# The inverse y transform of a Fourier mixer moved out of the spectral loop into the expert mix

## The chip, the core and the metric

The kernel runs on one core of a Trainium2 chip. The time is the device time of one execution in microseconds (us), taken as the median of several runs; the runs of the kernel before gave 1691.97 us (1688.64 to 1692.4). All data are float32. TensorE (PE) multiplies matrices, PEld is its weight load, ScalarE (ACT) evaluates functions and copies, VectorE (DVE) does elementwise work, GpSimd (POOL) computes a few powers and issues the stores to the scratch tensor, SyncE (SP) issues the loads and the stores of the output.

## The reference, cut to what matters

The input x is 8 images (batches) of 64 channels, 192 rows (y) and 192 columns (x).

```
h   = group_norm(x) ; xf = rfft2(h)                  # ortho
xm  = xf[:, :32, :32]                                # 32 y modes, 32 x modes kept
o1  = gelu(block_matmul(xm, w1) + b1)                # complex, 4 blocks of 16 channels
o2  = block_matmul(o1, w2) + b2
h   = irfft2(o2 in the 32 x 32 corner) + h + x       # residual
f   = gelu(conv1x1(group_norm(h), fe_w))             # features
gate = softmax(top4(gate_net(mean(f))) / 2)          # 4 of 16 experts per batch
out = h + sum_s gelu(conv1x1(f, shared_s)) / 2 + sum_k gate_k * gelu(conv1x1(f, expert_k))
```

The kernel writes the transforms as matrix products with cosines and sines; only the 32 x 32 corner is ever computed. The second group norm's mean and variance are worked out from the modes, so that no pass over the pixels is needed for them.

## The kernel before, in words

There are two phases, each with its program written out engine by engine. Every engine runs its own program in order and waits on semaphores.

**The spectral phase.** A batch is read as 8 tiles (`tile(q)`, loads at L345, 4 slots). `f1` (L425) is the forward y transform of a tile, ACT copies it out (`t_out`, L633), `turn` (L435) transposes it, ACT copies again (`turned_out`, L641), DVE sums the squares (`squares`, L800). A slot is free for the next load when f1 and the squares of its tile are done. `modes(b)` then takes the whole batch: the forward x transform (L456, called f2 in this text), transposes to channels (L467), the statistics, the two block products (L482, L487), transposes back (L499), and the inverse y transform (L525) in 6 stages of 64 rows; ACT copies each stage to a staging buffer (L672) and POOL stores it to the scratch tensor `g_scratch` (L750, 12 DMAs a batch, 3.1 MB). The tiles of batch b+1 stand between the steps of `modes(b)`; the loop runs 7 times, and `modes(7)` follows alone. Each batch's g comes back into `g_all` by 4 DMAs of 768 KB (L357).

**The mix.** A batch's pixels are 9 steps of 2048 columns in a ring of 10, and 18 units (v) of half a step. A unit is: `srows` (L548), the inverse x transform of g; DVE's image (L919), h = alpha * x + that; `fe` (L560), the feature convolution, and ACT's feature GELU (L689). After them stand 54 blocks a batch: 18 of the shared convolutions, then 36 of the four experts. A block m is two convolutions (L586, `conv(m, 0)` and `conv(m, 1)`, each in its own pair of PSUM banks), two GELUs (L698) into one of three y buffers, and one add on DVE (L931). A convolution waits for the GELU that frees its banks. The units of the next batch are laid behind blocks by `block_before`: one unit behind every second block from block 26 on, to block 6 of the next batch; units of batch 0 go two to a block at the start, the first six ahead of the mix. In blocks 11 to 15 a small gate network runs (L603 to L616 on PE, L711 to L717 on ACT, L761 a power on POOL), which chooses the experts.

The x of the next batch's first step is loaded (L352) once the experts are chosen, and its g at the same place.

## Time and profile before

| what | value |
|---|---|
| median of 3 runs | 1691.97 us (1688.64 to 1692.4) |
| profiled execution: its own time, its span | 1695.73 us, 1694.0 us |
| PE busy | 1509.3 us (89%) |
| DVE busy | 1448.8 us (86%) |
| ACT busy | 1301.4 us (77%) |
| POOL busy | 144.4 us (9%) |
| DMA | 282.08 MB, mean 167 GB/s |
| chain that ended last | PE 56%, ACT 22%, issue 10%, DMA 4%, POOL 4%, DVE 3% |

The span falls in four stretches: reading the first batch (to f2 of batch 0 at 64.24 us), the spectral loop (f2 of batch 1 at 116.82 us to f2 of batch 7 at 412.38 us, 49.26 us a batch), the last modes and the start of the mix, and the mix, whose batches follow each other at 148.81 us. A batch's place in the mix is told here by POOL's power of the gate (L761), once in each batch: 546.33 us in batch 0, 695.15 us in batch 1, and 1588.04 us in batch 7.

### The profile page before, as it was taken

What the parts mean: (1) busy time and instruction counts of PE and PEld (TensorE: products, weight loads), DVE (VectorE), ACT (ScalarE), POOL (GpSimd) and SP (SyncE); (2) the same over time, 40 slices, a digit from 0 to 9 for tenths busy, and PEclk for the clock granted to TensorE, in tenths of its full rate; (3) what the DMA queues carried; (4) which work ended last, traced back from release to release, by engine and by line L of the source; (5) the groups of instructions that cost most, each with busy time, mean ns of one, the idle gap of its engine ahead of it and who ended that gap; (6) DMA issues with size and microseconds to landing.
All of it is one profiled execution on the core that took longest, in us unless ns stands there. A gap on an engine that the chain in (4) does not pass through costs nothing.

```text
span 1694.0 us, 40240 instructions
## 1 busy us (share of the span) xinstructions
PE 1509.3 (89%) x16336; PEld 595.1 (35%) x16336; DVE 1448.8 (86%) x1522; ACT 1301.4 (77%) x1463; POOL 144.4 (9%) x156
## 2 busy tenths in 40 slices
PE   4899999998677899899989989998998999899896
PEld 2444544444232233233323323332332333233211
DVE  3577676675356999999999999999999999999998
ACT  1355555555256899989989998998999899899997
POOL 2020222222200000100000010000001000100100
PEclk8899999999799999999999999999999999999998
DMA  9999999986960776387277628727762873776034
GB/s 216 204 236 237 254 269 263 274 244 141 254 139 1 184 189 155 73 205 182 69 178 188 162 64 204 181 80 171 187 169 59 204 178 88 161 188 179 5 100 124
DMA packets 92524, 282.08 MB, mean 167 GB/s; under 512 B 13737, under 2 KB 14049, under 8 KB 90337
## 3 DMA queue, kind: packets, MB, share of 16 engines
q1 hardware_dynamic: 83744, 252.92, 61.0%
q0 software_dynamic: 8640, 27.17, 5.6%
q8 instruction: 104, 1.70, 0.4%
q14 instruction: 36, 0.29, 0.1%
HBM read 179.39 MB, written 100.66 MB: 165 GB/s over the span
## 4 chain that ended last, share of the span: by engine, by line
PE 56%; ACT 22%; issue 10%; DMA 4%; POOL 4%; DVE 3%; SPq 1%; POOLq 0%; DVEq 0%; ACTq 0%; PEldq 0%
PE ps L586 32%; ACT y_buf L698 19%; PE ps L548 7%; PE ps L560 6%; PE ps L425 4%; DMA big_h<-x 3%; PE ps L435 3%; POOL g_scratch L750 2%; POOL gt L761 1%; ACT big_f L689 1%; PE ps L482 1%; PE ps L499 1%; PE ps L487 1%; PE ps L525 1%; DVE big_h L931 1%
## 5 line engine op out<-in xcount | busy, mean ns | idle before, releaser
L698 ACT ACTIVATE y_buf<-ps,w_sel 128x1024 f32<-128x1024 f32 x576 | 623.7, 1113 | 68.6 <-PE ps L586 68.6
L931 DVE SCALAR_TENSOR_TENSOR big_h<-y_buf,gate,big_h 128x2048 f32<-128x2048 f32 x288 | 662.4, 2344 | 1.0
L586 PE MATMUL ps<-big_f,w_sel 64*64 64x512 f32 x4608 | 599.5, 606 | 50.6 <-ACT y_buf L698 50.4
L698 ACT ACTIVATE y_buf<-ps,w_cols 128x1024 f32<-128x1024 f32 x288 | 313.0, 1113 | 45.9 <-PE ps L586 45.2
L931 DVE SCALAR_TENSOR_TENSOR big_h<-y_buf,big_h 128x2048 f32<-128x2048 f32 x144 | 326.0, 2286 | 14.7 <-ACT y_buf L698 12.4
L586 PE MATMUL ps<-big_f,w_sh 64*64 64x512 f32 x2304 | 305.6, 607 | 33.7 <-ACT y_buf L698 33.7
L586 PEld LDWEIGHTS ps<-big_f,w_sel 64*64 64x64 f32 x4608 | 136.0, 132 | 422.2 <-ACT y_buf L698 310.8
L919 DVE SCALAR_TENSOR_TENSOR big_h<-big_h,alpha,ps 128x1024 f32<-128x1024 f32 x144 | 183.3, 1273 | 40.1 <-PE ps L548 35.8
L800 DVE CUSTOM_DVE_ANT_0 big_h<-big_h 128x576 f32<-128x576 f32 x256 | 177.9, 754 | 41.2 <-DMA big_h<-x 36.2
L689 ACT ACTIVATE big_f<-ps,febias 128x1024 f32<-128x1024 f32 x144 | 159.4, 1107 | 20.0 <-PE ps L560 20.0
L548 PEld LDWEIGHTS ps<-c_ix,g_all 64*64 64x64 f32 x3840 | 135.8, 134 | 95.7 <-issue 70.1
L425 PE MATMUL ps<-big_h,c_by 64*64 64x384 f32 x1536 | 143.2, 504 | 28.8 <-DMA big_h<-x 28.8
L548 PE MATMUL ps<-c_ix,g_all 64*64 64x192 f32 (+2 forms) x3840 | 154.0, 293 | 13.9 <-DVE big_h L919 12.8
L560 PE MATMUL ps<-big_h,fe_b 64*64 64x512 f32 x1152 | 151.8, 593 | 9.8 <-ACT big_f L689 9.8
L633 ACT ACTIVATE big_f<-ps 128x768 f32<-128x768 f32 x64 | 52.0, 812 | 128.9 <-PE ps L425 128.9
L586 PEld LDWEIGHTS ps<-big_f,w_sh 64*64 64x64 f32 x2304 | 78.9, 133 | 191.3 <-issue 190.3
L761 POOL TENSOR_TENSOR gt<-twos,gt 128x1 f32<-128x1 f32 x8 | 20.2, 2521 | 1064.6 <-DVE gt L941 1064.6
L425 PEld LDWEIGHTS ps<-big_h,c_by 64*64 64x64 f32 x1536 | 56.5, 136 | 95.7 <-issue 87.5
L641 ACT ACTIVATE big_f<-ps 96x512 f32<-96x512 f32 x128 | 69.0, 588 | 21.3 <-PE ps L435 20.7
L435 PE MATMUL ps<-c_eye,big_f 128*96 128x128 f32 x512 | 71.3, 284 | 9.2 <-ACT big_f L641 9.2
L560 PEld LDWEIGHTS ps<-big_h,fe_b 64*64 64x64 f32 x1152 | 45.9, 133 | 85.9 <-issue 82.2
L750 POOL DMA_DIRECT2D g_scratch<-g_all x84 | 69.0, 829 | 60.2 <-issue 31.5
(137 smaller groups left out, 692.4 us busy)
## 6 DMA issues: line engine op xcount, KB each, us to landing
big_h<-x SPq DMA_DIRECT2D x128, 576.0 KB, 9.9
big_h<-x SPq DMA_DIRECT2D x144, 512.0 KB, 7.9
out<-big_h SPq DMA_DIRECT2D x144, 512.0 KB, 5.8
g_all<-g_scratch SPq DMA_DIRECT2D x32, 768.0 KB, 11.7
g_scratch<-g_all POOLq DMA_DIRECT2D x84, 256.0 KB, 8.2
g_scratch<-big_h POOLq DMA_DIRECT2D x12, 256.0 KB, 9.5
w_sel<-p_experts SPq DMA_DIRECT2D x32, 32.5 KB, 1.8
y_buf<-k_ws POOLq DMA_DIRECT2D x1, 512.0 KB, 10.9
```

Source lines behind the costliest of these rows:

```text
L425: i = mm(ps[to, k, 0:2 * W], con["by"][rows, r * KR:(r + 1) * KR], xt[s][rows, u, :, r, :], start=(r == 0), stop=(r == YR - 1))
L435: i = nc.tensor.transpose(ps[0:HH, 2 + xc, c * P:(c + 1) * P], t_sb[q % 2][:, c, xc * HH:(xc + 1) * HH], con["eye"][:, :])
L548: i = mm(ps[to, 4 + q, at:at + width], g_all[k, p * QROW + y, :], con["ix"][k, x:x + width], start=True, stop=True)
L560: i = mm(ps[to, 6 + p, :], fe_b[k, :], h_q[k, q, pair_cols(b, v)], start=True, stop=True)
L586: i = mm(ps[to, 2 * c + q, :], w[rows, :], big_f[rows, v * PAIR + p * BANK:v * PAIR + (p + 1) * BANK], start=True, stop=True)
L641: i = a(dst, src, ACT.Copy)
L689: a(big_f[:, v * PAIR:(v + 1) * PAIR].rearrange("p (a n) -> p a n", a=2), ps[:, 6:8, :], ACT.Gelu, bias=febias[:, b:b + 1], accum_out=gf_p ...
L698: a(y_buf[m % YBUFS][:, :, c, :], ps[:, 2 * c:2 * c + 2, :], ACT.Gelu, bias=bias).then_inc(s_gelu, 1)
L750: pool.dma_start(g_dram[bass.ds(b, 1), ri * MODES + m:ri * MODES + m + 16, y:y + GY].rearrange("b m y c -> (b y) m c"), source[rows, g].re ...
L800: i = v.tensor_tensor_reduce(out=sq[q % 2][:, c, :], in0=xv, in1=xv, scale=1.0, scalar=0.0, op0=MUL, op1=ADD, accum_out=sq_cg[:, n:n + 1])
L919: stt(hv, hv, alpha[:, b:b + 1], ps[:, 4:6, :], MUL, ADD).then_inc(s_h, 1)
L931: stt(hv, y_buf[m % YBUFS].rearrange("p q j n -> p q (j n)"), 0.5 if i < SBLOCKS else gate[:, k:k + 1], hv, MUL, ADD)\
```

## The change

The inverse y transform leaves `modes(b)`. ACT copies the modes out twice, once as they are and once with the sign of the imaginary half turned (`st_signed`), both laid out in four groups of 16 channels; POOL stores both by 6 DMAs (1 MB a batch) to `modes_scratch`. SP loads a batch's modes into the ring slot that the batch's first x step will take, at the start of the mix of the batch before. There the inverse y transform is done in 8 rounds (`round_of_g`, 16 small matmuls with 96 columns each, and one ACT copy of 128 x 768, `g_out`), behind blocks 11, 13, 15, 17, 18, 20, 21 and 23, straight into `g_all`, which is now laid out channel by channel; so the stationary operand of `srows` is read 384 bytes apart (before: contiguous), and that of a round 64 bytes apart. The first x step of the next batch is loaded after the last round.

For batch 0 the rounds stand in `modes(7)`: four ahead of f2 and four behind it; its modes are loaded once the tiles of three batches are issued. The first 8 units of batch 0 (`EARLY`) stand between the later steps of `modes(7)`, and the rest go one to a block.

```diff
 def block_before(b, v):
     if b == 0:
-        return max(v // 2 - 3, -1)
+        return max(v - EARLY - 3, -1)
...
+ROUNDS, RC = 8, C // 16
+ROUND_AT = (11, 13, 15, 17, 18, 20, 21, 23)
...
+            with sp.Fori(0, 3 * NG // SLOTS) as r:
+                tiles(r)
+            sp.wait_ge(s_mst, MSTORES)
+            load_modes(0)
+            with sp.Fori(3 * NG // SLOTS, B * NG // SLOTS) as r:
+                tiles(r)
...
-            sp.wait_ge(s_gst, (B - 1) * GSTORES)
-            for part in range(2):
-                load_g(0, part)
             sp.wait_ge(s_f1, OPEN + B * NG)
             sp.wait_ge(s_square, OPEN + B * NG)
-            for n in range(4):
+            for n in range(STEPS - 1):
                 load_x(0, n)
-            sp.wait_ge(s_glast, GSTORES)
-            for n in range(4, STEPS):
-                load_x(0, n)
+            sp.wait_ge(s_g, ROUNDS)
+            load_x(0, STEPS - 1)
...
                 if b + 1 < B:
-                    sp.wait_ge(s_srow, OPEN + (b + 1) * PAIRS)
-                    for part in range(2):
-                        load_g(b + 1, part)
+                    sp.wait_ge(s_g, (b + 2) * ROUNDS)
                     load_x(b + 1, 0)
...
+            def round_of_g(b, j, bank=6):
+                if j == 0:
+                    pe.wait_ge(s_ml, (b + 1) * 32)
+                    if b:
+                        pe.wait_ge(s_feat, OPEN + b * PAIRS)
+                if j >= (2 if b == 0 else 1):
+                    pe.wait_ge(s_gall, b * ROUNDS + j - (1 if b == 0 else 0))
+                m_k = modes_at(b).rearrange("p q (m c) -> p q c m", c=16)
+                for n in range(RC):
+                    for h, to in enumerate(halves):
+                        for ch, rows in enumerate(halves):
+                            i = mm(ps[to, bank + ch, n * HH:(n + 1) * HH], m_k[rows, j // 4, j % 4 * RC + n], con["iy"][rows, h * HH:(h + 1) * HH],
+                                   start=True, stop=True)
+                i.then_inc(s_g, 1)
...
+                    if not tiles and q == 0:
+                        for j in range(4, ROUNDS):
+                            round_of_g(0, j, bank=j % 2 * 2)
+                    if not tiles and q >= 2:
+                        srows(0, q - 2, bank=0)
+                    if not tiles and q >= 3:
+                        fe(0, q - 3, bank=2)
...
-                for g in range(GSTEPS):
-                    if g == 1:
-                        tile(6)
...
-                    for ri, to in enumerate(halves):
-                        for odd, k in enumerate(halves):
-                            i = mm(ps[to, 4 + 2 * (g % 2) + odd, :], con["iy"][k, ri * H + y:ri * H + y + GY],
-                                   st_modes[k, n:n + BANK], start=True, stop=True)
-                    i.then_inc(s_g, 1)
+                tile(6)
...
+            def g_out(b, j, bank=6):
+                act.wait_ge(s_g, b * ROUNDS + j + 1)
+                a(g_all[:, :, :].rearrange("p (a c) y -> p a (c y)", a=2)[:, :, j * RC * HH:(j + 1) * RC * HH],
+                  ps[:, bank:bank + 2, 0:RC * HH], ACT.Copy).then_inc(s_gall, 1)
...
-                a(st_modes.rearrange("p (a n) -> p a n", a=2), ps[:, 4:6, :], ACT.Copy).then_inc(s_stw, 1)
+                a(st_modes.rearrange("p (g n c) -> p n g c", g=4, c=16), by_sixteen, ACT.Copy).then_inc(s_stw, 1)
```

PE's order at the end of the spectral loop, before (L525 is the inverse y transform, L435 the last turn, L511 and L515 the statistics), from the last tiles to the loop's end:

```order
L435 MATMUL ps<-c_eye,big_f 96x128 x8
L525 MATMUL ps<-big_f,c_iy 64x512 x4
L420 REGISTER_ALU
L425 MATMUL ps<-big_h,c_by 64x384 x12
L435 MATMUL ps<-c_eye,big_f 96x128 x8
L510 REGISTER_ALU
L511 MATMUL ps<-st,c_grp_all 128x2
```

The same place now (L428, L438, L558 are the lines of L425, L435, L511 before):

```order
L438 MATMUL ps<-c_eye,big_f 96x128 x8
L423 REGISTER_ALU
L428 MATMUL ps<-big_h,c_by 64x384 x12
L438 MATMUL ps<-c_eye,big_f 96x128 x8
L557 REGISTER_ALU
L558 MATMUL ps<-st,c_grp_all 128x2
```

The first stage of the inverse transform is gone from between two tiles; so are the five behind the last turn.

PE in `modes(7)` now, from the last turn of the loop on (L453 a round, L507 f2, L519 the transposes to channels, L534 the first block product, L465 srows, L477 fe, L539 the second product):

```order
L453 MATMUL ps<-c_iy,big_h 64x96 x64
L507 MATMUL ps<-big_f,c_bx 64x512 x16
L453 MATMUL ps<-c_iy,big_h 64x96 x64
L519 MATMUL ps<-c_eye,big_f 64x64 x32
...
L534 MATMUL ps<-big_f,w_w 128x512 x2
L465 MATMUL ps<-c_ix,g_all 64x64 x4
L465 MATMUL ps<-c_ix,g_all 64x192 x8
L465 MATMUL ps<-c_ix,g_all 64x64 x4
L477 MATMUL ps<-big_h,fe_b 64x512 x4
L539 MATMUL ps<-big_f,w_w 128x512 x2
```

Before, the same stretch held only f2, the transposes and the products, one behind the other. Four rounds now stand ahead of f2 and four behind it, and units stand between the products.

ACT in blocks 11 to 16 of a batch's mix now (L727 the GELU of a block, L748, L738, L742 and L744 the gate's, L665 the copy of a round):

```order
L748 ACTIVATE gt<-ps,bn 128x1
L665 ACTIVATE g_all<-ps 128x2x384
L727 ACTIVATE y_buf<-ps,w_cols 128x2x512
L738 ACTIVATE gt<-ps,w_cols 8x1
L727 ACTIVATE y_buf<-ps,w_cols 128x2x512 x3
L665 ACTIVATE g_all<-ps 128x2x384
L727 ACTIVATE y_buf<-ps,w_cols 128x2x512
L742 ACTIVATE gt<-ps,bn 64x1
L744 ACTIVATE h_wide<-w_g,gt 64x128
L727 ACTIVATE y_buf<-ps,w_cols 128x2x512 x3
L665 ACTIVATE g_all<-ps 128x2x384
```

The L665 rows are new; the rest stood there before in the same order.

## Rows read from the trace of the kernel before

**Rows 1.** Busy time by stretch: from:to, length, each engine, granted clock, DMA share, GB/s.
```profile
116.82:412.38 295.56, 278.28 (x3269) 141.95 (x3265) 210.22 (x610) 160.32 (x210) 63.37 (x82) 1.00 0.92 247
412.38:546.33 133.95, 94.22 (x1142) 42.79 (x1142) 62.49 (x68) 59.84 (x75) 18.25 (x24) 0.91 0.56 136
695.15:1588.04 892.89, 830.38 (x8992) 300.88 (x8988) 871.47 (x517) 815.69 (x889) 33.10 (x13) 1.00 0.62 150
```

**Rows 2.** Timeline of PE, end of one loop iteration: start, length, instruction, [idle before].
```profile
200.19 1.09 PE L525 MATMUL ps<-big_f,c_iy 64*64 64x512 f32 x8
201.10 2.12 PE L425 MATMUL ps<-big_h,c_by 64*64 64x384 f32 x24
...
208.70 1.05 PE L435 MATMUL ps<-c_eye,big_f 128*96 128x128 f32 x8 [1.14 <-ACT big_f L641]
209.68 1.95 PE L525 MATMUL ps<-big_f,c_iy 64*64 64x512 f32 x16
...
215.34 7.09 PE L456 MATMUL ps<-big_f,c_bx 96*64 96x512 f32 x32
```

**Rows 3.** Timeline of PE ahead of the first iteration, where no L525 stands.
```profile
61.94 1.05 PE L435 MATMUL ps<-c_eye,big_f 128*96 128x128 f32 x8 [1.26 <-ACT big_f L641]
64.24 10.41 PE L456 MATMUL ps<-big_f,c_bx 96*64 96x512 f32 x32 [1.25 <-ACT big_f L641]
```

**Rows 4.** DMA in 0 to 74 us, one load issue, and landing times.
```profile
DMA packets 7727, 16.26 MB, mean 220 GB/s; under 512 B 799, under 2 KB 1111, under 8 KB 7724
...
205.56 1.38 SPq L345 DMA_DIRECT2D big_h<-x  x2
...
big_h<-x SPq DMA_DIRECT2D x144, 512.0 KB, 7.9
```

**Rows 5.** Timeline of the last modes and the start of the mix.
```profile
420.58 2.09 PE L467 MATMUL ps<-c_eye,big_f 128*64 128x64 f32 x64 [1.12 <-ACT big_f L652]
...
428.16 3.78 PE L482 MATMUL ps<-big_f,w_w 128*128 128x512 f32 x4 [3.33 <-DVE big_f L841]
...
431.07 52.85 SPq L352 DMA_DIRECT2D big_h<-x  x18
...
433.15 3.48 PE L487 MATMUL ps<-big_f,w_w 128*128 128x512 f32 x4 [1.20 <-ACT big_f L658]
...
474.06 1.90 PE L586 MATMUL ps<-big_f,w_sh 64*64 64x512 f32 x16
```

**Rows 6.** Timeline of DVE's images at the start, alone and between blocks.
```profile
463.23 1.28 DVE L919 SCALAR_TENSOR_TENSOR big_h<-big_h,alpha,ps 128x1024 f32<-128x1024 f32 x1 [1.29 <-PE ps L548]
465.80 1.28 DVE L919 SCALAR_TENSOR_TENSOR big_h<-big_h,alpha,ps 128x1024 f32<-128x1024 f32 x1 [1.29 <-PE ps L548]
...
508.88 1.28 DVE L919 SCALAR_TENSOR_TENSOR big_h<-big_h,alpha,ps 128x1024 f32<-128x1024 f32 x1 [4.00 <-PE ps L548]
517.53 1.28 DVE L919 SCALAR_TENSOR_TENSOR big_h<-big_h,alpha,ps 128x1024 f32<-128x1024 f32 x1 [3.98 <-PE ps L548]
```

**Rows 7.** Timeline of ACT and DVE in the mix, batch 1.
```profile
684.25 2.12 ACT L698 ACTIVATE y_buf<-ps,w_cols 128x1024 f32<-128x1024 f32 x2
686.65 2.12 ACT L698 ACTIVATE y_buf<-ps,w_cols 128x1024 f32<-128x1024 f32 x2 [0.29 <-PE ps L586]
688.67 1.11 ACT L689 ACTIVATE big_f<-ps,febias 128x1024 f32<-128x1024 f32 x1
...
689.76 2.12 ACT L698 ACTIVATE y_buf<-ps,w_cols 128x1024 f32<-128x1024 f32 x2
...
698.62 0.35 ACT L711 ACTIVATE gt<-ps,bn 64x1 f32<-64x1 f32 x1 [0.54 <-PE ps L616]
...
710.90 20.45 DVE L931 SCALAR_TENSOR_TENSOR big_h<-y_buf,gate,big_h 128x2048 f32<-128x2048 f32 x9
```

**Rows 8.** Small matmul groups on PE, and ACT's copy of 128 x 768.
```profile
438.28 2.32 PE L499 MATMUL ps<-c_eye,big_f 64*32 64x64 f32 x128 [1.65 <-DVE big_f L846]
...
654.33 1.06 PE L548 MATMUL ps<-c_ix,g_all 64*64 64x64 f32 x32
655.21 1.04 PE L586 MATMUL ps<-big_f,w_sel 64*64 64x512 f32 x8
...
L633 ACT ACTIVATE big_f<-ps 128x768 f32<-128x768 f32 x64 | 52.0, 812 | 128.9 <-PE ps L425 128.9
```

More of the change, by code:

```diff
@@ L51 @@
 YBUFS = LEAD = 3
+EARLY = 8
 OPEN = 16
@@ L118, in pairs_behind @@
 def pairs_behind(m):
-    return [(b, v) for b in range(B) for v in range(PAIRS) if block_before(b, v) == m]
+    return [(b, v) for b in range(B) for v in range(PAIRS) if block_before(b, v) == m and (b or v >= EARLY)]
 def kind(m):
@@ L161, in constants @@
     eye = np.eye(P)
+    sign = np.where(np.arange(P) % KR < MODES, 1.0, -1.0)[:, None]
     top = (c < C)[:, None]
     named = dict(by=by, bx=bx.reshape(HH, 4 * KR), iy=iy, ix=ix, ws=ws, wx=wx,
-                 grp_top=grp_top, grp_all=same, eye=eye, top=top)
+                 grp_top=grp_top, grp_all=same, eye=eye, top=top, sign=sign)
     return {"k_" + n: np.ascontiguousarray(a, dtype=np.float32) for n, a in named.items()}
@@ L335, in _, with load_modes, tiles @@
                 sp.dma_start(con[name][:, :], d["k_" + name]).then_inc(s_first, 16)
-            with sp.Fori(0, B * NG // SLOTS) as r:
+            def load_modes(b):
+                for ch, rows in enumerate(halves):
+                    sp.dma_start(modes_at(b)[rows], m_dram[b, 2 * ch:2 * ch + 2].rearrange("q k v n -> k q (v n)")).then_inc(s_ml, 16)
+            def tiles(r):
                 for s in range(SLOTS):
@@ L445, in tile @@
                         turn(b + 1, q - 1)
-                pe.wait_ge(s_tt, OPEN + (b + 1) * NG)
-                pe.wait_ge(s_gw, OPEN + b * GSTEPS - 1)
+                    if not tiles and q == 0:
[5 more added lines that the diff above has]
+                        fe(0, q - 3, bank=2)
+                pe.wait_ge(s_tt, OPEN + (b + 1) * NG)
+                if not tiles:
+                    for j in range(4):
+                        round_of_g(0, j, bank=j % 2 * 2)
+                pe.wait_ge(s_stw, OPEN + 2 * b)
+                alone(pe)
                 tt_k = tt.rearrange("p h (k r) c -> p h r k c", r=2)
@@ L587, in conv @@
                 i.then_inc(s_conv, 1)
-            pe.wait_ge(s_gw, OPEN + B * GSTEPS)
-            srows(0, 0)
+            srows(0, EARLY - 1, bank=0)
+            for v in range(EARLY - 2, EARLY):
+                fe(0, v, bank=2)
+            pe.wait_ge(s_stw, OPEN + 2 * B)
+            pe.wait_ge(s_spec, OPEN + B)
+            srows(0, EARLY)
+            pe.wait_ge(s_feat, OPEN + EARLY)
             for b, v in pairs_behind(-1):
@@ L649, in tile @@
                         turned_out(b + 1, q - 1)
+                    if not tiles and q == 0:
+                        for j in range(4, ROUNDS):
+                            g_out(0, j, bank=j % 2 * 2)
+                    if not tiles and q >= 3:
+                        features(0, q - 3, bank=2)
+                if not tiles:
+                    for j in range(4):
+                        g_out(0, j, bank=j % 2 * 2)
                 act.wait_ge(s_f2, OPEN + b + 1)
@@ L719, in _ @@
                     behind(m - LEAD - 1)
+                if b + 1 < B and i in ROUND_AT:
+                    g_out(b + 1, ROUND_AT.index(i))
         @block.gpsimd
@@ L736, in _, with modes @@
             nc.gpsimd.tensor_tensor(bn[:, 8:10], bn[:, 6:8], mhalf[:, :], ALU.pow).then_inc(s_bnrstd, 1)
-            def modes(b, source, stored, first=False):
+            def modes(b, first=False):
                 pool.wait_ge(s_var, 2 * b + 1)
@@ L872, in modes @@
                 stt(s_(20), s_(21), s_(26), col(GN2B), MUL, SUB).then_inc(s_nb2, 1)
+                if not tiles:
+                    tile(6)
                 link(v.tensor_copy(scale2[:, bass.ds(b, 1)], s_(26)))
@@ L877, in modes @@
                 assert n_chain[0] == CHAIN, n_chain
-                tile(6)
+                if tiles:
+                    tile(6)
                 tile(7)
```

192 lines of the change are left out of this document (94 added, 98 removed).

## The prediction

> **What bounds the kernel now.** I read the busy time by stretch first, then the timeline of PE in each stretch, then who waits for whom. In the spectral loop an iteration takes 295.56 / 6 = 49.26 us and PE is busy 278.28 of 295.56 us at full clock [rows 1]: PE sets the pace. DMA moves 247 GB/s there [rows 1], but no engine waits for a load in the loop. The last modes and the start of the mix (412.38 to 546.33 us) are a chain of steps in which nobody is busy for half the time: PE 94, DVE 62, ACT 60 of 134 us [rows 1]. In the mix a batch takes 892.89 / 6 = 148.8 us; DVE is busy 871 and PE 830 of 893 us [rows 1]. What the reader is to see there is that two chains run side by side. DVE adds at 20.45 / 9 = 2.27 us a block [rows 7]; PE and ACT hand the PSUM banks to each other at 2.40 us a block, from the GELU pair at 684.25 to that at 686.65 [rows 7], though ACT's own work for the pair is 2.0 to 2.1 us. So between blocks 7 and 26, where no units stand, PE and ACT are the slower chain, and DVE follows close behind. That is where the rounds are put.
>
> The sum is made against the profiled span of 1694.0 us; the execution took 1695.73 us, and the median of the runs is 1691.97 us, 3.8 us less. I take the saving from the one off the other.
>
> **Part 1, the loop loses the inverse y transform.** Its first stage holds PE from 200.19 to 201.10 = 0.91 us; the last five from 209.68 to 215.34 = 5.66 us, with the waits for ACT's copies in them [rows 2]. Behind the last turn f2 needs ACT's copy of that turn. Where no L525 stands between, f2 starts 64.24 - 61.94 = 2.30 us after the turn starts [rows 3]; in the loop it is 215.34 - 208.70 = 6.64 us [rows 2]. So 4.34 us go there. Of the first stage's 0.91 us I keep 0.85: the last turn waits 1.14 us for ACT [rows 2], ACT's chain moves up with f1, and the statistics (L515) that DVE hands over at a fixed time have just that wait as cover. Together 5.2 us an iteration: 49.26 to 44.1, over 7 iterations **36.3 us**. ACT's second copy of the modes replaces six copies; POOL's 6 issues replace 12; both have room (ACT is busy 160 of 296 us, POOL 63 [rows 1]).
>
> What is late next is the load of x. A tile is 1.18 MB, and at 220 GB/s, the rate while loads run without a pause [rows 4], it takes 5.35 us; 8 tiles take 42.9 us of the new 44.1. The queue stands still before the load at 205.56 us, which waits for DVE's squares of tile 5 [rows 4]; following the four slots through an iteration at the new period, each tile still lands 2 us or more before it is needed. Batch 0's modes (1 MB, 4.8 us of that queue) come in once, between tiles 23 and 24: I allow 1 us. If the loads set the pace after all, a period is 42.9 plus the pause of about 3.5 us: 46.4, and the part gives 20 us. Bounds: 17 and 38 us.
>
> **Part 2, the last modes and the start.** Before, it is 133.95 us from f2 to the power of batch 0 [rows 1], of which 61.7 to the first convolution (474.06 us) [rows 5] and 72.3 behind it. Now, counted from where f2 could start:
> - Four rounds ahead of f2: the first two back to back, then at the pace of ACT's copy: 3.2 us. Four behind f2, with ACT's copy of xk among theirs: the transposes L467, at +8.2 before [rows 5], start at +13.7.
> - Unit 0's srows and image stand ahead of the first statistics: 0.9 + 1.3 us. The first product starts at +23.5 instead of +15.8. It runs at the lower clock now (3.78 us; 1.98 us in the loop), as PE idled before it [rows 5], and I expect the same still.
> - Units 1 to 5 stand between the remaining steps. DVE's image (1.28 us [rows 6]) goes ahead of its sums, and each of the last two statistics products waits behind an srows and an fe that wait for an image: +1.3, +3 and +3 us, and 2 to 3 us around the second product. L515 comes at about +50 instead of +34.4.
> - Units 6 to 10 follow at the pace that images have alone, 465.80 - 463.23 = 2.57 us [rows 6]. The first convolution starts at +67.5, that is 6 us later than before, but with 11 units done instead of 6.
> - Behind it, before, the other 12 units stood two to a block, and a block with two units took 517.53 - 508.88 = 8.65 us [rows 6]: six of them 52 us. Now 7 blocks have one unit each: DVE 2.27 + 1.2 us, PE two convolutions, an srows and an fe, 3.5 us: I take 3.6 us, 25 us in all. With 3.5 us to the first add and 14.2 us from the last image to the power, as in later batches, the power is at +110.
>
> That is 134 - 110 = **24 us**. The x loads start as soon as the last squares are done, no longer behind 3.1 MB of g at 431.07 us [rows 5]; at 4.8 us a step they land ahead of each image. If the lower clock holds through the units or the chain is longer than I count, 12 us; if PE stays at full clock and the steps overlap, 32.
>
> **Part 3, the rounds in the mix.** 56 rounds (7 batches of 8) are new. None was ever run, so I bound one. PE: 32 records of 64 columns of weights, as in the srows form that holds PE 655.21 - 654.33 = 0.88 us [rows 8]. ACT: a copy of 128 x 768 lasts 0.81 us, pitch about 0.71 [rows 8]. If nothing overlapped, a round would cost 0.88 + 0.71 = 1.59 us; if DVE were the only bound, nothing. The nearest row is a feature behind a block: it puts 0.86 us on PE and 1.19 us on ACT, and makes the block 689.76 - 686.65 = 3.11 us instead of 2.40 [rows 7]: 0.71 us. A round has 0.48 us less for ACT but as much for PE. By ACT's share alone it is 2.02 + 0.71 - 2.40 = 0.33 us; laying the convolutions of two blocks out with the round between them I get 0.40 to 0.46. I take 0.45. Of the 8 rounds, the one behind block 13 lies in ACT's wait for the gate (0.54 us [rows 7]) and gives back 0.4. A batch: 8 x 0.45 - 0.4 = 3.2 us; seven: **22.4 us lost**. DVE is just behind PE and ACT, so almost nothing of this is hidden. Ends for the range: 0 and 0.71 us a round.
>
> The gate's mm and copies are shifted with the chain, no more. SP now waits for the last round before the first x step of the next batch: it is issued right behind block 23, 5 blocks (10.8 us) before DVE's image, and such a load lands in 7.9 us [rows 4]; behind it in SP's queue stand the stores of step 0, which are not ready earlier. Nothing. The modes' load replaces 3.1 MB of g. Nothing.
>
> The stationary operands are now read with gaps. The transposes L499 load 32 words 128 bytes apart: 128 records in 2.32 us, 18.1 ns each, 0.57 ns a word; L548 now has contiguous words at 27.5 ns for 64, 0.43 ns [rows 8]. So gaps cost between nothing and a factor of 1.3 a word; L499 may well be held by its matmuls, and I take nothing. The Trainium skill, SBUF — State Buffer (the section on the DMA port swizzle) says that SBUF is read in lines of 16 bytes, that at least two hits in a line are needed for full bandwidth, and that each access to a new line pays. By that rule every word of these loads would pay; its price stands under the rivals.
>
> Sum: -36.3 + 1.0 - 24 + 22.4 = -37 us: a span of 1657, and a median of 1691.97 - 37 = **1655 us**.
>
> **The rivals.**
> - *The rounds are hidden.* DVE has 871 of 893 us busy [rows 1], so a chain that has DVE as its only bound would take them free: 1655 - 22 = 1633 us. Against it: ACT waits for PE before nearly every GELU pair (0.29 us [rows 7]), and never for a y buffer.
> - *Loads set the loop's pace*: 46.4 us an iteration, 16 us of part 1 lost, 1671 us. For it: only 1.2 us an iteration are left; against: four slots.
> - *The start gives half*, 12 us: 1667 us, with a feature-like 0.71 us for each round (+14.6 us) 1682.
> - *Gapped weights (slower).* If a word costs f times as much, a group of 32 records grows by 0.88 (f - 1) us, and one of 24 records (two srows of three) from the point where 0.66 f passes its 0.86 us. A batch has 6 and 12 of these srows and 8 rounds. At f = 1.3: 8 x 1.6 + 7 x 2.1 = 27 us more, still 10 us faster than before. It decides at f = 1.37. At f = 2: 8 x 10.8 + 7 x 7.0 = 135 us more, 1790 us. For it: the contiguous form is the only one timed with 64 words, and a gap of 384 bytes stands nowhere; against it: L499 at 0.57 ns a word [rows 8]. The rule of the skill's SBUF page named above points to this side; the trace so far bears it out at most by the factor 1.3.
>
> **How the numbers follow.** Forecast 0.50, with 1645 to 1666 as its own range; rounds hidden 0.08; load-paced loop 0.12; start half, or rounds at 0.71: 0.13; gapped weights 0.17, of which 0.13 beyond the deciding point. The range 1638 to 1684 holds the forecast, the load-paced loop, the weak start and f up to 1.3, and leaves out the hidden rounds and the slower part. About 0.2% (3.4 us) is what this kernel's measurement can tell from no change. Faster 0.82; same 0.04; slower 0.14.
>
> **What would show it.** The distance between two f2: 44.1 us; 46.4 with PE waiting for big_h<-x if loads bound. The power of batch 0 at about 487 us (412.38 - 36.3 + 110 + 1). The distance of two batches' powers: 152.0 us; 148.8 if hidden, above 154.5 if the rounds are worse than a feature. The pitch of an srows group: 0.86 to 0.88 us; above 1.1 and PE's waits for ACT gone from the mix if gapped weights cost. The forecast is wrong if f2 of batch 7 is later than 385 us or a batch of the mix takes more than 157 us.

## The result and the profile after

| | before | after |
|---|---|---|
| median of the runs | 1691.72 us (1688.64 to 1696.15, 8 runs) | 1680.03 us (1676.01 to 1684.44, 8 runs) |
| ratio to before, 95% interval | | 0.9929 [0.9909, 0.9949] |
| profiled execution: time, span | 1695.73, 1694.0 us | 1676.08, 1674.4 us |
| first f2 to the rounds' start (before: to f2 of batch 7) | 348.14 us | 313.21 us |
| from there to the power of batch 0 | 133.95 us | 123.62 us |
| a batch in the mix | 148.81 us | 152.6 us |

The change makes the kernel 11.7 us faster; the forecast was 37 us. A second set of runs of the same kernel gave 1677.99 us, 0.9928 [0.9905, 0.9951].

The busy time by stretch of the kernel after, to be held against [rows 1] (from:to, length, then PE, PEld, DVE, ACT, POOL busy, granted clock, DMA share, GB/s):

```profile
107.98:376.94 268.96, 247.43 (x2977) 136.93 (x2977) 209.61 (x613) 130.87 (x180) 27.12 (x48) 0.99 1.00 232
376.94:500.56 123.62, 96.79 (x1378) 52.05 (x1382) 65.78 (x84) 60.26 (x78) 5.02 (x10) 0.89 0.44 100
653.19:1568.39 915.20, 856.45 (x10496) 373.01 (x10492) 879.08 (x517) 841.26 (x936) 33.08 (x12) 1.00 0.53 132
```

These are the loop (from f2 of batch 1), the last modes with the start of the mix, and six batches of the mix: 915.20 / 6 = 152.5 us where 893 / 6 = 148.8 us stood. In the loop the DMA share is now 1.00: PE still paces it, but the loads have nothing to spare. Over the whole start the DMA share is 0.44, but from 382 to 427 us, while the x loads run, it is full:

```profile
382.00:427.00 45.00, 29.63 (x472) 17.93 (x472) 14.86 (x29) 9.89 (x13) 0.56 (x1) 0.81 1.02 226
```

In just this time PE stops twice. The next view is the timeline of PE in the last modes of the kernel after (start, length, instruction, [idle before <- what ended it]); it is to be held against [rows 5]:

```profile
376.94 4.27 PE L453 MATMUL ps<-c_iy,big_h 64*64 64x96 f32 x128 [1.17 <-ACT big_f L660]
...
392.36 1.62 PE L519 MATMUL ps<-c_eye,big_f 128*64 128x64 f32 x48
397.49 0.69 PE L519 MATMUL ps<-c_eye,big_f 128*64 128x64 f32 x16 [3.51 <-issue]
...
400.46 1.99 PE L465 MATMUL ps<-c_ix,g_all 64*64 64x192 f32 x24
407.07 3.78 PE L534 MATMUL ps<-big_f,w_w 128*128 128x512 f32 x4 [4.62 <-DVE big_f L888]
...
417.60 2.31 PE L551 MATMUL ps<-c_eye,big_f 64*32 64x64 f32 x128
419.84 0.59 PE L465 MATMUL ps<-c_ix,g_all 64*64 64x192 f32 x2
426.21 1.55 PE L465 MATMUL ps<-c_ix,g_all 64*64 64x192 f32 x16 [5.78 <-issue]
```

In two places PE stops in the middle of one group of transposes or products, for 3.51 and 5.78 us, and no semaphore ends the wait ("issue"). Before had no such stop in this stretch. The rows also show four rounds at 4.27 us, where I had counted 3.2, and the first product (L534) at the lower clock (3.78 us), as forecast.

The last view is that of the weight loads, first those of `srows` before, then three of the kernel after (mean ns of one behind the comma):

```profile
L548 PEld LDWEIGHTS ps<-c_ix,g_all 64*64 64x64 f32 x3840 | 135.8, 134 | 95.7 <-issue 70.1
```

```profile
L465 PEld LDWEIGHTS ps<-c_ix,g_all 64*64 64x64 f32 x3840 | 161.4, 189 | 87.0 <-issue 72.6 <-DVE big_h L843 13.0
L598 PEld LDWEIGHTS ps<-big_f,w_sel 64*64 64x64 f32 x4608 | 144.0, 133 | 375.9 <-ACT y_buf L727 291.2 <-issue 83.1
L453 PEld LDWEIGHTS ps<-c_iy,big_h 64*64 64x64 f32 x2048 | 72.3, 204 | 24.8 <-issue 19.6 <-ACT g_all L665 3.6 <-ACT big_f L660 1.4
```

All load 64 x 64 words. The contiguous ones take 134 ns (`srows` before) and 133 ns (the convolutions, L598); those of `srows` now (L465), 384 bytes apart, 189 ns, and those of a round (L453), 64 bytes apart, 204 ns.

### The profile page after: what moved, and what is told of

Same layout as the page of the kernel before. It is cut to its first block, busy times and chain, and to the rows that moved or that the text cites. A ratio compares the mean times of both kernels' runs of the same rounds, so it can differ in the third digit from the quotient of the medians.

```text
span 1674.4 us, 43359 instructions
## 1 busy us (share of the span) xinstructions
PE 1503.2 (90%) x18000; PEld 681.8 (41%) x18000; DVE 1455.7 (87%) x1522; ACT 1298.7 (78%) x1487; POOL 93.9 (6%) x109
## 4 chain that ended last, share of the span: by engine, by line
PE 45%; issue 24%; ACT 24%; DVE 3%; DMA 3%; POOL 1%; SPq 0%; POOLq 0%; DVEq 0%; ACTq 0%; PEldq 0%
PE ps L598 30%; ACT y_buf L727 20%; PE ps L465 8%; PE ps L477 6%; DMA big_h<-x 3%; ACT g_all L665 2%; DVE big_h L974 1%; ACT big_f L670 1%; DVE big_h L843 1%; DVE big_h L834 1%; SPq L352 0%; POOL modes_scratch L786 0%; ACT gt L748 0%; POOL gt L795 0%; POOL modes_scratch L783 0%
## 5 line engine op out<-in xcount | busy, mean ns | idle before, releaser
L727 ACT ACTIVATE y_buf<-ps,w_sel 128x1024 f32<-128x1024 f32 x576 | 621.2, 1113 | 67.6 <-PE ps L598 67.6
L598 PE MATMUL ps<-big_f,w_sel 64*64 64x512 f32 x4608 | 589.6, 602 | 48.7 <-ACT y_buf L727 48.7
L727 ACT ACTIVATE y_buf<-ps,w_cols 128x1024 f32<-128x1024 f32 x288 | 313.0, 1113 | 30.6 <-PE ps L598 30.3
L598 PE MATMUL ps<-big_f,w_sh 64*64 64x512 f32 x2304 | 298.6, 600 | 31.2 <-ACT y_buf L727 31.1
L598 PEld LDWEIGHTS ps<-big_f,w_sel 64*64 64x64 f32 x4608 | 144.0, 133 | 375.9 <-ACT y_buf L727 291.2
L465 PEld LDWEIGHTS ps<-c_ix,g_all 64*64 64x64 f32 x3840 | 161.4, 189 | 87.0 <-issue 72.6
L465 PE MATMUL ps<-c_ix,g_all 64*64 64x192 f32 (+2 forms) x3840 | 165.6, 305 | 13.6 <-DVE big_h L843 7.5
L428 PE MATMUL ps<-big_h,c_by 64*64 64x384 f32 x1536 | 145.5, 510 | 28.2 <-DMA big_h<-x 28.1
L477 PE MATMUL ps<-big_h,fe_b 64*64 64x512 f32 x1152 | 154.2, 599 | 1.7 <-ACT big_f L670 1.7
L598 PEld LDWEIGHTS ps<-big_f,w_sh 64*64 64x64 f32 x2304 | 81.7, 133 | 167.7 <-issue 164.4
L428 PEld LDWEIGHTS ps<-big_h,c_by 64*64 64x64 f32 x1536 | 57.7, 137 | 94.2 <-issue 82.2
L453 PEld LDWEIGHTS ps<-c_iy,big_h 64*64 64x64 f32 x2048 | 72.3, 204 | 24.8 <-issue 19.6
L477 PEld LDWEIGHTS ps<-big_h,fe_b 64*64 64x64 f32 x1152 | 47.3, 135 | 73.9 <-issue 67.7
L438 PE MATMUL ps<-c_eye,big_f 128*96 128x128 f32 x512 | 70.3, 281 | 4.5 <-ACT big_f L660 4.5
```

The source lines that it names most:

```text
L428: i = mm(ps[to, k, 0:2 * W], con["by"][rows, r * KR:(r + 1) * KR], xt[s][rows, u, :, r, :], start=(r == 0), stop=(r == YR - 1))
L438: i = nc.tensor.transpose(ps[0:HH, 2 + xc, c * P:(c + 1) * P], t_sb[q % 2][:, c, xc * HH:(xc + 1) * HH], con["eye"][:, :])
L453: i = mm(ps[to, bank + ch, n * HH:(n + 1) * HH], m_k[rows, j // 4, j % 4 * RC + n], con["iy"][rows, h * HH:(h + 1) * HH], start=True, stop ...
L465: i = mm(ps[to, bank + q, at:at + width], g_all[k, :, p * QROW + y], con["ix"][k, x:x + width], start=True, stop=True)
L477: i = mm(ps[to, bank + p, :], fe_b[k, :], h_q[k, q, pair_cols(b, v)], start=True, stop=True)
L598: i = mm(ps[to, 2 * c + q, :], w[rows, :], big_f[rows, v * PAIR + p * BANK:v * PAIR + (p + 1) * BANK], start=True, stop=True)
```

## The experiments

The runs of one kernel mostly lie 4 to 9 us apart, once 13.5 us, so the sizes below are read from the profiled spans, stretch by stretch, and the medians say what is left of them.

**The same kernel once more.**

> The changed kernel once more, for a second profile of it. Its 8 runs lie in two groups, near 1676 and near 1683 us, and the prediction's sum came out 17 us too low for the profiled one. Theory A (PE waits for its own instructions behind the x loads of batch 0: gaps of 3.5 and 5.8 us that no semaphore explains, at 394 and 420 us): these two gaps are there again at the same two places, and if this run is one of the slow group it has more or longer ones of them, or a second loop iteration of 47 us. Theory B (the gaps are chance): they are gone or elsewhere.

1677.99 us (4 runs). The two stops came again, 3.81 us in L519 (398.99) and 5.83 us in L465 (427.49): the same instructions, hence no accident of one execution.

**The x loads held back.**

```diff
             for n in range(STEPS - 1):
+                if n >= 2:
+                    sp.wait_ge(s_h, OPEN + 2 * n - 3)
                 load_x(0, n)
```

> The x loads of batch 0 from the third step on wait until the image three units back is done, so that the queue is no longer full from 380 to 415 us. Theory A (PE's instruction fetch waits behind those loads): the gaps of 3.5 and 5.8 us at the transposes and behind the transposes back shrink below 1 us; the power of batch 0 comes 6 to 9 us earlier, 492 to 495 us instead of 500.6, and the time falls by as much, 1667 to 1674 us. Theory B (PE simply eats straight code faster than it is fetched, whatever else the DMA does): gaps stay within 1 us of 3.5 and 5.8, the time stays at 1676 to 1684 us or rises if an image now waits for its x.

1673.51 us (4 runs), 0.9904 [0.9887, 0.992]. PE's timeline of this kernel at the same two places:

```profile
400.08 2.08 PE L521 MATMUL ps<-c_eye,big_f 128*64 128x64 f32 x64
...
421.89 0.59 PE L467 MATMUL ps<-c_ix,g_all 64*64 64x192 f32 x2
423.44 0.93 PE L467 MATMUL ps<-c_ix,g_all 64*64 64x192 f32 x17 [0.96 <-issue]
```

The first stop is gone, the second is down from 5.78 to 0.96 us. From the rounds' start to the power it takes 497.94 - 384.68 = 113.3 instead of 123.6 us. The median fell less, by 4.5 us against the runs above; the loop of this profile was 7.5 us longer (320.7 instead of 313.2 us), with four f2 slower than 7.09 us, which come up again below. The issue of the x loads (SP's timeline), in the kernel after and in this one:

```profile
380.46 33.11 SPq L366 DMA_DIRECT2D big_h<-x  x18
```

```profile
388.17 69.58 SPq L366 DMA_DIRECT2D big_h<-x  x18
```

So issuing the 18 x loads (512 KB each) in one row is what stopped PE. The DMA view of the kernel after says what PE waited for: beside the x loads there is one packet of the instruction queue in the stretch of each stop (packets, MB, share of the 16 engines; 393 to 398 us, then 421 to 427 us):

```profile
q1 hardware_dynamic: 304, 1.10, 100.9%
q8 instruction: 1, 0.02, 1.7%
```

```profile
q1 hardware_dynamic: 370, 1.35, 101.5%
q8 instruction: 1, 0.02, 1.4%
```

In windows of 0.5 us the two packets lie at 394.5 and 423.0 us, about 3 us ahead of PE's next instruction (397.49 and 426.21 us). That they are PE's is inferred from this, as the queue's view names no engine. The place is one in the instruction stream: a later kernel (the first of those with filled waits, below) has 5 small products, 10 matmul instructions, more in the program ahead of it, and its stops stand exactly 10 instructions earlier:

```profile
400.65 1.32 PE L519 MATMUL ps<-c_eye,big_f 128*64 128x64 f32 x26 [3.79 <-issue]
...
429.48 0.45 PE L551 MATMUL ps<-c_eye,big_f 64*32 64x64 f32 x8 [6.77 <-issue]
```

that is before the last 26 instead of the last 16 of L519, and before the last 8 of L551 instead of behind the first 2 of the L465 that follows. The Trainium skill, Runtime: NRT & Kernel Launch (section on instruction fetch mechanics) says that a sequencer gets its instructions block by block by a DMA queue of its own, and that this is mostly hidden. The first half fits the packets; the second does not hold at these two places, where PE stood still for 3.51 and 5.78 us.

A full queue alone does not explain it. The kernel before had one, too, from 436 to 468 us, with three instruction packets in it (444.5, 458 and 467 us):

```profile
436.00:468.00 32.00, 20.48 (x338) 10.20 (x340) 14.05 (x26) 10.72 (x13) 10.35 (x13) 0.89 1.00 280
```

PE had no stop there; it waited for DVE or ACT before nearly every step, and a late instruction may lie under such a wait. Why before was spared was not tested.

**g laid out so that `srows` reads its weights contiguously.**

```diff
-g_all = sb("g_all", [P, C, HH])
+g_all = sb("g_all", [P, HH, C])
...
-mm(ps[to, bank + q, at:at + width], g_all[k, :, p * QROW + y], con["ix"][k, x:x + width],
+mm(ps[to, bank + q, at:at + width], g_all[k, p * QROW + y, :], con["ix"][k, x:x + width],
```

> g_all is laid out row by row again, so srows reads its weights contiguously; the copy of a round writes it with a stride instead. Theory C (gapped weights cost in the srows of 32 records, 1.14 instead of 0.88 us pitch, and this holds up PE): pitch back to 0.88, the batch of the mix falls from 152.5 by about 6 x 0.15 to 6 x 0.26, that is to 151.0 to 151.6 us, the whole by 7 to 12 us. Theory D (the images' stretch is set by DVE and ACT, gapped weights fall into PE's spare time): pitch back to 0.88 and the batch unchanged within 0.3 us. If the strided write makes ACT's copy longer than 0.81 us, the batch gains that much a round.

1675.17 us (4 runs), 0.9911 [0.9894, 0.9927]. The weight loads of this kernel, and six batches of its mix:

```profile
L465 PEld LDWEIGHTS ps<-c_ix,g_all 64*64 64x64 f32 x3840 | 138.4, 136 | 98.0 <-issue 79.0 <-DVE big_h L843 13.8
```

```profile
652.22:1561.68 909.46, 855.16 (x10496) 357.83 (x10492) 876.06 (x517) 842.60 (x936) 33.10 (x12) 1.00 0.53 133
```

A load falls from 189 to 136 ns, a batch from 152.6 to 151.7 us: the gaps of `srows` cost 0.95 us a batch, 6.7 us in seven. The median is only 2.8 us below the 1677.99 of the runs above, less than the 7 us that I expected at least. ACT's copy, which now reads PSUM 384 bytes apart and writes 16 words at a time with gaps between them, lasts 809 ns as before. The gap in a round's own weights (64 bytes) was left as it was; its price is inside that of the rounds, next.

**No rounds in batches 1 to 7** (`round_of_g` and `g_out` only count their semaphores; g of batch 0 is used throughout).

> The rounds of batches 1 to 7 are left out, their matmuls and their copies both (g of batch 0 stays in place and the output is not the reference's); all waits stay. Theory C/D: the batch of the mix is 148.8 us plus what gapped srows cost: 148.8 (D) or 149.7 to 150.4 us (C). If rounds alone make the 3.7 us, it is 148.8; the time falls by 22 to 26 us to 1652 to 1658 us.

1661.12 us (2 runs). A batch takes 149.8 us: the rounds cost 152.6 - 149.8 = 2.8 us, and the 1.0 us left above the 148.81 us of before is what the gaps cost by the run above.

**The rounds' products, with ACT copies of one column** in batches 1 to 7.

> ACT's copy of a round shrinks to one column for batches 1 to 7 (g of those batches is not written and the output is not the reference's); the rounds' matmuls stay. The rounds cost 2.8 us a batch in full. By ACT's share (0.33 us of a round, the prediction's smaller bound), the copy is what counts: the batch of the mix falls from 152.6 to 150.4 us or less. If PE's 0.88 us counts alone, which the gap of PE behind a pair of convolutions (about 0.4 us) covers in part, it stays at 151.5 to 152.6 us.

1675.07 us (2 runs); the mix of this kernel:

```profile
652.50:1565.72 913.22, 856.52 (x10496) 372.64 (x10492) 879.13 (x517) 815.57 (x936) 33.10 (x13) 1.00 0.53 132
```

913.22 / 6 = 152.2 us. ACT has 26 us less to do in six batches and the batch is 0.3 us shorter: of the 2.8 us, some 2.5 stay with the products and a copy of 169 ns instead of 809. I had priced ACT as the larger part of a round (0.33 us of it "by ACT's share alone").

**The first modes loaded by POOL** instead of SP, in its own queue.

> Batch 0's modes are loaded by POOL's queue right after they are stored, not by SP between tiles 23 and 24. Theory E (the 1 MB in the x queue makes one to three loop iterations 46 to 47.6 us, since the loads have 1.2 us an iteration to spare, and this also spreads the runs over 1676 to 1684): all seven iterations are 44.2 to 44.8 us, the rounds of batch 0 start at 373 to 375 us, the median falls by 3 to 6 us to 1673 to 1676 and the spread shrinks under 4 us. Theory F (the loads set the pace by themselves): one or two iterations stay above 46 us, the median stays within 2 us of 1679.

1681.57 us (4 runs), 0.9939 [0.992, 0.9958]: no gain. Its loop took 323.3 us (to the rounds' start) instead of 313.2, and the reason is another one than the load of the modes. Two iterations of it, in the windows view and in PE's timeline (f2 at the start of each):

```profile
204.93:252.46 47.53, 44.23 (x497) 23.36 (x497) 34.93 (x103) 21.86 (x31) 4.57 (x9) 0.93 0.96 220
298.38:342.63 44.25, 40.95 (x497) 22.73 (x497) 34.98 (x103) 21.85 (x31) 4.59 (x9) 1.00 1.03 237
```

```profile
204.93 10.38 PE L505 MATMUL ps<-big_f,c_bx 96*64 96x512 f32 x32 [1.35 <-ACT big_f L658]
...
298.38 7.09 PE L505 MATMUL ps<-big_f,c_bx 96*64 96x512 f32 x32 [1.35 <-ACT big_f L658]
```

The same instructions behind the same wait, but in the first the granted clock is at the lower level (0.50 in the windows from 206 to 210 us): f2 lasts 10.38 instead of 7.09 us, and the iteration is 3.3 us longer. Five of the loop's f2 were slow in this profile, together by 13.0 us. Without them the loop would have taken 323.3 - 13.0 = 310.3 us by this estimate, 2.9 less than in the kernel after: moving the load may well bring what theory E says, but here the clock hides it.

**No units between the steps of the last modes** (`srows`, `fe`, the features and the images of the first units stand behind them).

> The first 8 units of batch 0 stand behind modes(7), none between its steps; the rounds stay where they are. Theory G (the units between the steps lengthen the chain of the modes about as much as they save): from the start of the rounds (376.9 us) the statistics product L515 comes at about +46 instead of +61.7 us, 11 units follow at 2.6 to 2.8 us, and the first convolution stands at +74 to +78 instead of +81.9 us: power of batch 0 4 to 8 us earlier. The prediction's theory (the units are hidden in the chain's waits): they come on top of it, first convolution at +90 or later, 8 us slower.

1677.98 us (4 runs), against 1677.99 and 1680.03 us with them. The start takes 122.9 us instead of 123.6. The units between the steps, a visible part of the change, bring nothing here. With them gone, the second stop is gone too (only the one in L515 is left, 3.54 us), so the two might have cancelled; the kernel with late units, below, tests that.

**Three edits together**: held-back loads, contiguous weights, modes by POOL.

> Paced x loads of batch 0, g_all row by row, and the modes load on POOL's queue together. If the three parts add up (4 to 6 us, 6 us and 3 to 6 us off the changed kernel's 1679), 1662 to 1666 us; if pacing and the modes load act on the same thing, 1668 us.

1665.4 us (6 runs), 0.9851 [0.9826, 0.9876]. No stop above 0.7 us; start 114.1 us, a batch 151.7 us.

**PE's waits in the loop filled.** Four kernels; the edit of the first (the second has no filling, the other two have it as well):

```diff
+                if tiles:
+                    mm(ps[:, 7, 0:P], con["eye"][:, :], con["eye"][:, :], start=True, stop=True)
                 pe.wait_ge(s_nb2, b + 1)
                 mm(ps[:, 6, 4:5], par["fe"][:, :], st[:, 20:21], start=True, stop=True).then_inc(s_fs, 1)
                 tile(8)
+                if tiles:
+                    for n in range(4):
+                        mm(ps[:, 7, n * P:(n + 1) * P], con["eye"][:, :], con["eye"][:, :], start=True, stop=True)
```

> The changed kernel with five small products (128 columns of the identity, into a bank that nobody reads) in PE's waits at the end of a loop iteration: one ahead of L561, four ahead of f2. They are extra work, nothing else is changed. Theory H: the long iterations are those in which f2 runs at the lower clock (10.38 us instead of 7.09), and the clock falls because PE now stands idle there for 0.5, 0.4 and 1.35 us, where the inverse y transform stood before. Then every f2 lasts 7.09 us, the rounds start by 378 us, and the median is 1674 to 1677 us with the runs within 3 us of each other. Rival I: the loads of x set the pace in some iterations (DMA share 1.0) and the lower clock only follows from PE's wait for them; then the filling changes nothing: 1676 to 1684 us, some iterations of 46 to 48 us.

> The changed kernel with the first batch's x loads held back to two steps ahead of DVE's images, and g_all laid out so that the weights of srows are contiguous; the first modes stay with SP. If the two gains add (-10.4 us at the start, -6 us in the mix from -0.95 a batch), the profiled span is 1674.4 - 16.5 = 1658 us when the loop is as in the changed kernel's own profile, and up to 8 us more when f2 runs at the lower clock in some iterations. Median 1662 to 1667. If POOL's load of the modes had a part in the earlier combination, this one is slower than its 1665.4 by over 2 us.

> The two gains of the run before and the five small products in PE's waits. By theory H the loop keeps its 44.3 us a batch in every run: median 1659 us, runs within 3 us, and faster than the same kernel without the products by 3 to 6 us. By rival I both medians are the same.

> The same as the run before, with all units of batch 0 behind the last modes (none between the steps). In the changed kernel that made no difference (1677.98 against 1677.99 us), because the gap in the instruction stream of 5.8 us lay among the early units: without them it was gone (start 118.7 against 119.4 us from f2). With the x loads held back that gap is gone either way, so the early units should now bring something: without them 3 to 7 us slower than the run before. If they bring nothing by themselves, the two are within 2 us.

| kernel | median (runs) | ratio | rounds' start to power | a batch |
|---|---|---|---|---|
| filled | 1679.02 us (6) | 0.9916 [0.9896, 0.9935] | 125.3 us | 152.6 us |
| held back, contiguous | 1663.47 us (5) | 0.9839 [0.9817, 0.986] | 114.7 us | 151.6 us |
| the same, filled | 1663.5 us (5) | 0.9826 [0.9802, 0.9851] | 116.1 us | 151.7 us |
| the same, units late | 1666.99 us (5) | 0.9851 [0.9831, 0.9871] | 117.0 us | 151.6 us |

The second was forecast at a span of 1658 us and had 1658.7: the gains of the start and of the mix add, and POOL's load had no part in them. Theory H has its mechanism partly borne out, and its times not. In the five profiles of kernels with filled waits (these three and the two below) none of the 30 f2 behind such a wait (batches 1 to 6) was slow; in the ten without, 11 of 60, but all of them in four of the ten executions. The first f2 (batch 0), which is filled in the last two kernels only, tells more: in three unfilled executions it was slow and so was the next; in two with a filled loop it was slow and the next was not. One of each, first the three edits together, then the third row of the table:

```profile
63.50 8.78 PE L507 MATMUL ps<-big_f,c_bx 96*64 96x512 f32 x32 [1.78 <-ACT big_f L660]
109.42 10.40 PE L507 MATMUL ps<-big_f,c_bx 96*64 96x512 f32 x32 [1.35 <-ACT big_f L660]
```

```profile
63.18 10.24 PE L509 MATMUL ps<-big_f,c_bx 96*64 96x512 f32 x32 [1.62 <-ACT big_f L667]
110.57 7.09 PE L509 MATMUL ps<-big_f,c_bx 96*64 96x512 f32 x32 [0.46 <-ACT big_f L667]
```

That is the direction of theory H, on few executions. But the medians are the same (1679.02 against 1680.03 and 1677.99; 1663.5 against 1663.47), and the runs lie about as far apart. Late units cost 0.9 us of the start; the medians differ by 3.5 us, with intervals that overlap. The early units are worth 1 us of the start, and whether they bring the 3 to 7 us that I expected of them is left open.

**The first batch filled, and then the last modes.** The same small products, in the first of the two kernels in PE's waits of the first batch as well (the first f2 included), in the second also in PE's waits of `modes(7)` (4 ahead of the second statistics product, 14 ahead of the first product, 8, 8 and 4 ahead of the `srows` of units 4 to 6).

> The kernel with held-back x loads, contiguous weights and filled waits in the loop, and now also with small products in PE's waits for x in the first batch (4 to 6 behind each turn from tile 3 on, 5 ahead of the first f2). In the profiles so far the first f2 took 7.09 us in some and 8.8 to 10.4 us in others; where the loop was filled, no later one was slow. Theory H carried on: if the clock in the first 380 us is what makes the runs of one kernel differ by 6 to 9 us, every f2 now takes 7.09 us, the rounds start at 375 to 377 us, the median is 1657 to 1660 us and the runs lie within 3 us. Rival J: the runs differ for another cause (the loads of x themselves, the length of the gaps in PE's instruction stream): the median stays at 1663 us and the runs spread over 6 us or more, whatever f2 shows.

> The run before with small products also in PE's waits of the last modes: 4 ahead of L531, 14 ahead of the first product (L536), 8, 8 and 4 ahead of the srows of units 4, 5 and 6. Question: how much of the start is the lower clock. If PE at full clock shortens the chain, L536 takes 1.98 instead of 3.74 us, the srows of units 4 and 5 1.1 instead of 2.0 us and their features 1.1 instead of 1.6: 1.8 + 2.8 = 4 to 5 us less from the rounds' start to the power of batch 0 (114.7 us without). If the waits are set by DVE, POOL and the x loads alone, 1.8 us or less; if the filling itself is late (a product at the lower clock takes 0.5 us, 14 of them 7), up to 3 us more.

1665.91 us (1663.72 to 1667.76, 5 runs), 0.9849 [0.9835, 0.9862], and 1661.63 us (1660.74 to 1663.08, 5 runs), 0.9822 [0.9809, 0.9835]. In the first, every f2 took 7.09 us, and yet the rounds started at 380.13 us, later than in the kernel after. PE's timeline of its first iteration shows a part of why:

```profile
94.42 0.86 PE L430 MATMUL ps<-big_h,c_by 64*64 64x384 f32 x2
98.60 2.16 PE L430 MATMUL ps<-big_h,c_by 64*64 64x384 f32 x22 [3.32 <-issue]
```

A stop without a semaphore again, 3.32 us, now in an iteration in which the loads run without a pause (DMA share 0.99). In the second kernel it is there too (2.75 us at 98.30), and each of the two waits once for x, 2.15 and 1.99 us. So theory H is wrong in what matters: with no slow f2 left, the loop is no shorter, and waits for x and for instructions show in it. The stop stands in these two kernels alone; the one with late units, where only the loop is filled, had no slow f2 either and started its rounds at 375.7 us. Whether the longer program of the first batch put the stop there was not tested. Rival J did not come as put, either: the median rose, and the runs lie 4.0 us apart. In the start the filling does help: 493.28 - 383.60 = 109.7 us, against 116.0 in the kernel just before it, from which it differs only in these products, and 114.7 in the kernel with unfilled waits (4 to 5 us less than that were expected). PE's timeline of the second kernel:

```profile
404.24 3.39 PE L583 MATMUL ps<-c_eye 128*128 128x128 f32 x28
408.92 1.98 PE L540 MATMUL ps<-big_f,w_w 128*128 128x512 f32 x4 [1.29 <-DVE big_f L912]
```

The first product takes 1.98 instead of 3.74 us (3.78 in the kernel after), and the granted clock of the stretch is 1.00 instead of 0.91 unfilled (0.89 in the kernel after). This kernel has the lowest median of all that compute the whole output, 1.8% below before, where the change alone is 0.7% below. Nearly all of that comes from the held-back loads and the contiguous weights: without any filling they have 1663.47 us, and the intervals of the two ratios overlap.

## Why the prediction was right in parts, and wrong in its size

The spans fell by 19.6 us where the terms gave 37; the medians fell by 11.7. Of the 37 us, 13.7 were missed in the start and 3.7 in the mix, which leaves 19.6; the other 8 us lie between the profiled executions and the medians.

**Part 1, the loop: close, in part by luck.** f2 of batch 7 could start 35.4 us earlier (376.94 instead of 412.38 us); the terms had 35.3. An iteration takes 44.25 to 44.3 us when nothing disturbs it (forecast: 44.1). The luck: 0.5 of the 35.4 us come from the first batch, before the loop, and the profiled execution of before had its first f2 at the lower clock, 52.58 us for that iteration instead of 49.26. Without these 3.3 us the loop gained 34.9 - 3.3 = 31.6 us. The largest piece of the difference is the load of the modes, for which I had allowed 1 us. The iteration behind the one in which it is issued took 47.3 us, 3 us more than the others: PE waits longer for DVE ahead of the first product, and runs on at the lower clock. The same product in the iteration before it and in this one:

```profile
126.91 1.98 PE L534 MATMUL ps<-big_f,w_w 128*128 128x512 f32 x4 [1.06 <-DVE big_f L888]
...
173.13 2.89 PE L534 MATMUL ps<-big_f,w_w 128*128 128x512 f32 x4 [2.48 <-DVE big_f L888]
```

With the modes loaded by POOL and f2 at full clock (the three edits together) that iteration took 44.24 us.

**Part 2, the start: the step that failed**, 24 us forecast, 133.95 - 123.62 = 10.3 measured. The sum of the steps was nearly right for a kernel without the stops: its last convolution-to-power piece, forecast 42.5, took 41.7 us (500.56 - 458.88); the first convolution, forecast at +67.5, came at +81.9, and with the loads held back at +71.6. The sentence that failed is the one on the x loads: "The x loads start as soon as the last squares are done", booked as harmless because they land early enough for the images. They do; what they delay is PE's instructions, which stood on no list of mine. In place of this the runs showed two stops of PE, 3.51 and 5.78 us, and with the loads held back 10.3 us less for the start. That is 10.3 of the 13.7 us missed. Two smaller terms go with it: a round is 1.05 us when rounds stand back to back, so that each group of four takes 4.2 us, where I had 3.2 for the first, and the lower clock covers more than the first product (filling the waits is worth 5.0 to 6.3 us by the last run). With the loads held back and the waits filled, the start takes 109.7 us. That this meets the forecast of 110 is luck: the forecast had counted with the lower clock, and so had other steps too short.

**Part 3, the rounds: near in size, by other shares, and short by a term taken as nothing.** A batch grew by 3.8 us instead of 3.2; seven cost 26.1 instead of 22.4 us (1568.39 - 500.56 against 1588.04 - 546.33). The rounds themselves cost 2.8 us of it, less than forecast, and mostly by their products, where I had given ACT's copy the larger part. The other 1.0 us is the weights read with gaps, which "may well be held by its matmuls, and I take nothing". My reading of L499, 0.57 ns a word against 0.43 [rows 8], was the right hint: f comes out at 189 / 134 = 1.4 for the load alone. A group of 24 records hides all of it (0.87 us as before) and one of 32 grows from 0.88 [rows 8] to 1.04 us, f = 1.2 in the rival's own terms; with contiguous weights it is back at 0.88. The slower side of that rival, from 1.37 on, did not come in the time. The Trainium skill, SBUF — State Buffer (the section on the DMA port swizzle) has the rule that an access to a new line of 16 bytes pays: by direction the trace agrees, by 55 to 70 ns on a load of 64 words, and most of it lies under the products.

**The rivals.** "Rounds hidden" is out (2.8 us a batch). "Loads set the loop's pace" did not come as put, 46.4 us in each iteration, but the loop runs at a DMA share of 1.00, and the filled kernels show this limit right behind PE's. "The start gives half" was the one that came nearest in size (10.3 against 12 us), for the most part by another cause than those I named.

**From 19.6 to 11.7.** The profiled execution of before lay at 1695.73 us, 4 us above its median, 3.3 of which are the slow first f2; that of after lay at 1676.08, 4 us below its own. I had taken "the saving from the one off the other". After's runs lie in two groups, four at 1676 to 1678 and four at 1682 to 1684 us. The mean granted clock goes with them: 0.983 to 0.985 in the first four, 0.979 to 0.982 in the others. A mean lower by 0.004 over 1680 us is 6.7 us worth of clock by this estimate, the size of the distance between the groups. Whether the clock made these runs longer or longer waits lowered the clock is not shown, as only the mean of each run is on record. In the profiles the loop varies by up to 11 us (312.2 to 323.3 us up to the rounds), by f2 at the lower clock, waits for x and stops in the instruction stream; each of these was seen, and with PE's waits in the loop filled the first was gone from it, but no median fell by it. The runs agreed best (within 2.3 us, at clocks of 0.992 to 0.995) in the last kernel, where the start was filled as well, which points to the start; one set of five runs does not show it.

## What to carry to other kernels

When loads run without a pause, look at what else comes through the DMA engines: here a packet of the instruction queue lay in each stop, and a row of loads issued "as early as possible" stopped TensorE for 3 to 7 us at a time. Where such stops show, issue loads a step or two ahead of their use, not all at once. Look in the timeline for idle time ended by "issue" in the middle of one group: it belongs to no wait of the program. Before a saving is taken from one profiled execution, compare that execution with the median, and lay out stationary operands contiguously where the copy that writes them takes no longer for it.

## What the runs showed of the hardware

- Stops of PE without a semaphore behind x loads at 225 GB/s, with a packet of the instruction queue in each of the two looked at: 3.2 to 3.8 us for the first, in all eight profiles with the loads issued at once, and 5.7 to 6.8 us for the second, in the seven of them with units between the steps; at most 0.96 us in those places in the seven profiles with the loads held back.
- Weight loads of 64 x 64 words: 133 to 136 ns contiguous, 189 ns at a distance of 384 bytes, 204 ns at 64 bytes. ACT's copy of 128 x 768 takes 809 ns whether it reads and writes in order, or reads PSUM 384 bytes apart and writes 16 words at a time.
- The same 32 instructions of f2 behind the same 1.35 us wait: 7.09 or 10.38 us, by the granted clock. With the waits ahead of them filled by products that nobody reads, 7.09 us in 30 of 30 (five executions); unfilled, in 49 of 60 (ten executions, the slow ones all in four).
